# The first head's x and weights in pieces of four chunks, with five sums open in all banks of PSUM

## What was changed

The loads of the first head are cut along the 16 chunks into four pieces of four chunks: a piece of an x block is 128 rows of 2048 values, and one transfer brings the same four chunks of all five weights. The queue alternates x piece and weight piece for the first block. TensorE goes through a block piece by piece, and in each piece through the five projections, four matmuls each, so that five sums are open at a time; the 20 groups rotate through all eight banks of PSUM (`psS` and `psG`). The first scores wait for all twenty evictions of head 0, since they use the same banks. Head 0's matmuls move from `unit` to `first_piece`.

```diff
--- before.py
+++ after.py
@@ -54,9 +54,10 @@
             return [E(nc.semaphore(n)) for n in names]
 
 
-        sLAM, sXA, sXB, sXC, sXD = sems("sLAM", "sXA", "sXB", "sXC", "sXD")
-        sX = [sXA, sXB, sXC, sXD]
-        sW0 = sems(*[f"sW0{i}" for i in range(NM)])
+        sLAM = E(nc.semaphore("sLAM"))
+
+        sX = [sems(*[f"sX{tb}{p}" for p in range(4)]) for tb in range(NB)]
+        sW0 = sems(*[f"sW0{p}" for p in range(4)])
         sW = sems(*[f"sW{i}" for i in range(WSLOTS)])
 
 
@@ -88,6 +89,9 @@
         psS = [E(nc.psum_tensor(f"psS{i}", [128, 1024], F32)) for i in range(3)]
         psG = E(nc.psum_tensor("psG", [128, 1024], F32))
 
+        def bank(i):
+            return (psS + [psG])[i // 2][:, (i % 2) * 512:(i % 2) * 512 + 512]
+
 
         order = [("p", 0, g) for g in range(GPH)]
         for w in range(NB * H):
@@ -122,7 +126,7 @@
             qk = [A(nc.sbuf_tensor("qk0", [128, 4 * S], BF16))]
             vt = A(nc.sbuf_tensor("vt", [128, S], BF16))
             vv = [A(nc.sbuf_tensor("vv0", [128, NT, 128], BF16))]
-            with nc.sbuf_tensor("w0", [128, NM * 2048], BF16) as w0:
+            with nc.sbuf_tensor("w0", [128, NM, 2048], BF16) as w0:
                 pass
             sc_ = A(nc.sbuf_tensor("sc", [128, 3 * S], F32))
             e1 = A(nc.sbuf_tensor("e1", [128, 4 * S], BF16))
@@ -134,8 +138,10 @@
 
             @blk.gpsimd
             def _(g):
-                def w0load(i):
-                    g.dma_start(out=w0[:, i * 2048:(i + 1) * 2048], in_=w_d[i]).then_inc(sW0[i], 16)
+                def w0load(p):
+                    g.dma_start(out=w0[:, :, p * 512:(p + 1) * 512],
+                                in_=w_d[0:NM, :, p * 512:(p + 1) * 512].rearrange("m p c -> p m c"),
+                                ).then_inc(sW0[p], 16)
 
                 def wload(i):
                     if i >= NM + WSLOTS:
@@ -145,8 +151,9 @@
                     g.dma_start(out=wr[:, (i % WSLOTS) * 2048:(i % WSLOTS + 1) * 2048],
                                 in_=w_d[i]).then_inc(sW[i % WSLOTS], 16)
 
-                def xload(tb):
-                    g.dma_start(out=xw[:, tb * 8192:(tb + 1) * 8192], in_=xt_d[tb]).then_inc(sX[tb], 16)
+                def xload(tb, p):
+                    g.dma_start(out=xw[:, tb * 8192 + p * 2048:tb * 8192 + (p + 1) * 2048],
+                                in_=xt_d[tb, :, p * 2048:(p + 1) * 2048]).then_inc(sX[tb][p], 16)
 
                 def scale_maps(s):
                     h = s // NT
@@ -158,12 +165,12 @@
                     g.tensor_scalar(p, p, rr[:, (s % 4) * 2 + 1:(s % 4) * 2 + 2], neglam[:, h:h + 1],
                                     OP.mult, OP.mult).then_inc(sSC, 1)
 
-                w0load(0)
-                xload(0)
-                for i in range(1, NM):
-                    w0load(i)
+                for p in range(4):
+                    xload(0, p)
+                    w0load(p)
                 for tb in range(1, NB):
-                    xload(tb)
+                    for p in range(4):
+                        xload(tb, p)
                 for i in range(NM, NM + WSLOTS):
                     wload(i)
                 g.wait_ge(sNL, 1)
@@ -223,19 +230,12 @@
                     n = pos[("p", h, grp)]
                     i = NM * h + m
                     if c == 0:
-                        if h == 0:
-                            if tb == 0:
-                                te.wait_ge(sW0[m], 16)
-                            if m == 0:
-                                te.wait_ge(sX[tb], 16)
-                        elif tb == 0:
+                        if tb == 0:
                             te.wait_ge(sW[i % WSLOTS], 16 * ((i - NM) // WSLOTS + 1))
-                        if n >= 2:
-                            te.wait_ge(sGE, n - 1)
-                    wsrc = w0[:, m * 2048 + c * 128:m * 2048 + (c + 1) * 128] if h == 0 else \
-                        wr[:, (i % WSLOTS) * 2048 + c * 128:(i % WSLOTS) * 2048 + (c + 1) * 128]
+                        te.wait_ge(sGE, n - 1)
                     mm = te.matmul(
-                        psG[:, (n % 2) * 512:(n % 2) * 512 + 512], wsrc,
+                        psG[:, (n % 2) * 512:(n % 2) * 512 + 512],
+                        wr[:, (i % WSLOTS) * 2048 + c * 128:(i % WSLOTS) * 2048 + (c + 1) * 128],
                         xw[:, tb * 8192 + c * 512:tb * 8192 + (c + 1) * 512],
                         start=(c == 0), stop=(c == NC_ - 1))
                     if c == NC_ - 1:
@@ -249,7 +249,9 @@
                         te.wait_ge(sGE, pos_of(h, 2 * half + 1, 2 * a + 2) + 1)
                     if qt % 4 == 0:
                         te.wait_ge(sGE, pos_of(h, qt // 4, 2 * a + 1) + 1)
-                    if k >= 3:
+                    if k < 3:
+                        te.wait_ge(sGE, GPH)
+                    else:
                         te.wait_ge(sDR, k - 2)
                     q = qk[h % 2][:, 2 * a * S + qt * 128:2 * a * S + (qt + 1) * 128]
                     for n in range(2):
@@ -279,9 +281,26 @@
                     else:
                         pv(a, u % NC_)
 
+                def first_piece(tb, p, m):
+                    n = tb * NM + m
+                    if m == 0:
+                        te.wait_ge(sX[tb][p], 16)
+                        if tb == 0:
+                            te.wait_ge(sW0[p], 16)
+                    if p == 0 and n >= 8:
+                        te.wait_ge(sGE, n - 7)
+                    for c in range(4 * p, 4 * p + 4):
+                        mm = te.matmul(bank(n % 8), w0[:, m, c * 128:(c + 1) * 128],
+                                       xw[:, tb * 8192 + c * 512:tb * 8192 + (c + 1) * 512],
+                                       start=(c == 0), stop=(c == NC_ - 1))
+                    if p == 3:
+                        mm.then_inc(sG, 1)
+
+                for tb in range(NB):
+                    for p in range(4):
+                        for m in range(NM):
+                            first_piece(tb, p, m)
                 done = GPH * NC_
-                for u in range(done):
-                    unit(u)
                 for k in range(4 * NSTEP):
                     score(k // 4, k % 4)
                     upto = unit_limit(k)
@@ -296,7 +315,7 @@
             def _(sc):
                 def evac(n):
                     kind, a, grp = order[n]
-                    src = psG[:, (n % 2) * 512:(n % 2) * 512 + 512]
+                    src = bank(n % 8) if n < GPH else bank(6 + n % 2)
                     sc.wait_ge(sG, n + 1)
                     if kind == "v":
                         if a >= 2:
```

## What the kernel has to compute

```python
x = L0_attn_x                      # [8, 2048, 2048], one batch entry per core
# per head (16 heads of 128 columns), S = 2048 tokens
q1, k1, q2, k2, v = (heads(x @ w.T) for w in (q1_w, k1_w, q2_w, k2_w, v_w))
attn1 = softmax(q1 @ k1.T / sqrt(128));  attn2 = softmax(q2 @ k2.T / sqrt(128))
a = (attn1 - lam[h] * attn2) @ v
x = layernorm(x + concat(a) @ o_w.T)
q, in_scale = per_token_quant_int8(x)
x = layernorm(x + float16((q @ weight.T) * in_scale * w_scale + bias))
```

## Baseline

| | |
|---|---|
| time, median of 3 runs | 2481.11 us (2480.93 to 2483.36) |
| time of the profiled execution | 2479.16 us |
| its span, slowest core | 2477.6 us (all cores 2467.9 to 2477.6) |
| mean granted TensorE clock, by core | 0.960 to 0.964 |
| TensorE matmul busy | 2287.2 us, 92% of the span |
| VectorE busy | 2111.9 us, 85% |
| ScalarE, GpSimd busy | 1337.9 and 1330.5 us, 54% each |
| chain that ended last | TensorE 76%, VectorE 11%, issue 5%, DMA 3% |

### Its profile

How to read it: one execution, slowest core, us unless ns; L and a number is a source line. 1 busy time by engine, 2 the same in 40 slices (tenths; PEclk the granted TensorE clock), 3 DMA queues, 4 the chain that set the end, 5 groups by cost and what they waited for, 6 DMA issues and landing times.

```text
span 2477.6 us, 34897 instructions; the slowest of 8 cores (2467.9 to 2477.6 us)
## 1 busy us (share of the span) xinstructions
PE 2287.2 (92%) x10240; PEld 985.6 (40%) x10240; DVE 2111.9 (85%) x3185; ACT 1337.9 (54%) x1570; POOL 1330.5 (54%) x634
## 2 busy tenths in 40 slices
PE   5999999999999999999999999999965069999995
PEld 2444444444444444444444444444411024444442
DVE  0399999999999999999999999999998037777776
ACT  0367666676667666766667666766665011111111
POOL 1177777777777777777777777777767110000000
PEclk9999999999999999999999999999966589999997
DMA  9356656666566666566666766565544883434422
GB/s 155 64 99 106 115 98 112 110 109 107 103 113 107 107 105 110 99 115 114 102 110 101 116 103 110 99 117 102 97 79 85 146 278 104 109 103 118 129 77 69
DMA packets 687784, 272.83 MB, mean 110 GB/s; under 512 B 668400, under 2 KB 668400, under 8 KB 682736
## 3 DMA queue, kind: packets, MB, share of 16 engines
q1 hardware_dynamic: 670608, 201.38, 41.5%
q0 software_dynamic: 16992, 69.21, 16.8%
HBM read 148.91 MB, written 25.17 MB: 70 GB/s over the span
## 4 chain that ended last, share of the span: by engine, by line
PE 76%; DVE 11%; issue 5%; DMA 3%; another core or an unknown queue 2%; ACT 2%; DVEq 0%; SPq 0%; POOL 0%; ACTq 0%; POOLq 0%
PE psG L237 44%; PE psS L257 18%; PE psG L269 9%; PE psS L476 2%; DMA xw<-xT 2%; ACT dump L518 2%; DVE sc L354 2%; DMA oc<-osc 1%; PE psS L496 1%; DVE tf L607 1%; DVE xr L612 1%; DVE f L610 1%; PE psG L496 1%; DVE lv L588 1%
## 5 line engine op out<-in xcount | busy, mean ns | idle before, releaser
L324 ACT ACTIVATE e<-sc,mx 128x2048 bf16<-128x2048 f32 x512 | 1025.1, 2002 | 565.4 <-DVE sc L354 564.9
L237 PE MATMUL psG<-xw,wr 128*128 128x512 bf16 x4800 | 1183.2, 379 | 3.6 <-ACT qk L312 2.2
L155 POOL TENSOR_SCALAR e<-e,rr 128x2048 bf16<-128x2048 bf16 x256 | 503.6, 1967 | 601.9 <-DVE rr L361 601.9
L158 POOL TENSOR_SCALAR e<-e,rr,neglam 128x2048 bf16<-128x2048 bf16 x256 | 768.3, 3001 | 0.0
L354 DVE TENSOR_SCALAR_CACHE_REDUCE sc<-psS 128x1024 f32<-128x1024 f32 x512 | 619.4, 1210 | 101.7 <-PE psS L257 99.6
L237 PEld LDWEIGHTS psG<-xw,wr 128*128 128x128 bf16 x4800 | 457.4, 98 | 606.4 <-issue 81.0
L354 DVE TENSOR_SCALAR_CACHE_REDUCE sc<-psS,mx 128x1024 f32<-128x1024 f32 x512 | 654.4, 1278 | 33.8 <-PE psS L257 1.6
L257 PE MATMUL psS<-qk 128*128 128x512 bf16 x2048 | 626.7, 389 | 40.5 <-DVE sc L354 38.1
L366 DVE TENSOR_TENSOR e<-e 128x2048 bf16<-128x2048 bf16 x256 | 550.7, 2151 | 4.0 <-POOL e L158 4.0
L269 PE MATMUL psG<-dt,vv 128*128 128x512 bf16 x1024 | 268.9, 387 | 63.9 <-DMA dt<-e 61.3
L257 PEld LDWEIGHTS psS<-qk 128*128 128x128 bf16 x2048 | 196.8, 98 | 310.5 <-issue 86.8
(11 more groups left out here) (45 smaller groups left out, 673.9 us busy)
## 6 DMA issues: line engine op xcount, KB each, us to landing
wr<-wqkv POOLq DMA_DIRECT2D x75, 512.0 KB, 8.0
xr<-x SPq DMA_DIRECT2D x16, 1024.0 KB, 5.3
out<-xr SPq DMA_DIRECT2D x16, 1024.0 KB, 5.2
xw<-xT POOLq DMA_DIRECT2D x4, 2048.0 KB, 48.3
osc<-ot SPq DMA_DIRECT2D x64, 128.0 KB, 2.9
xw<-wo POOLq DMA_DIRECT2D x16, 512.0 KB, 27.7
oc<-osc SPq DMA_DIRECT2D x16, 512.0 KB, 6.9
wf<-wffn POOLq DMA_DIRECT2D x16, 512.0 KB, 18.0
```

Of the source, the lines that this page charges most:

```text
L155: g.tensor_scalar(p, p, rr[:, (s % 4) * 2:(s % 4) * 2 + 1], 1.0, OP.mult, OP.mult).then_inc(sSC, 1)
L158: g.tensor_scalar(p, p, rr[:, (s % 4) * 2 + 1:(s % 4) * 2 + 2], neglam[:, h:h + 1], OP.mult, OP.mult).then_inc(sSC, 1)
L237: mm = te.matmul(psG[:, (n % 2) * 512:(n % 2) * 512 + 512], wsrc, xw[:, tb * 8192 + c * 512:tb * 8192 + (c + 1) * 512], start=(c == 0), st ...
L324: sc.activation(out, sc_[:, (i % 3) * S:(i % 3 + 1) * S], AF.Exp, bias=mx[:, col:col + 1], scale=-1.0, accum_out=zs[:, (s % 4) * 2 + a:(s ...
```

## Measured

Change in run time: -0.32%.

The changed kernel takes 2473.65 us (median of 7 runs, 2472.88 to 2474.66) against 2481.8 us before; the ratio is 0.9968, with a 95% interval of 0.9955 to 0.998. That is 8.1 us less. The profiled execution took 2473.65 us itself, and its slowest core spans 2472.0 us.

The account below looks back on a forecast made before the run. Bound first by the load, then by TensorE: first block at 34 us, then 54 to 59 us of matmuls, stage end near 90 to 93 instead of 101.8 us; allowances leave 8.5 us saved, so 2472.5 us, range 2468 to 2478.

Parts of the forecast that it names:

- that wait and that clock: Before the second x block's matmuls: TensorE stands still 6.08 us, then runs matmuls 0.42 us apart instead of 0.22.
- When the first block lands: Head 0's loads: all five weights and the first x block, 4.72 MB at 161 GB/s from about 4.8 us, land at 34 us.
- weight rows of 1 KB: First head's weight pieces: rows of 1 KB instead of 4 KB, for which 2 us were allowed.
- Half clock for the last piece: First x block: a half clock after the gaps between pieces would cost the last piece up to 2.5 us.
- What is left to do after the load: Head 0's projections: the remaining 20 + 240 matmuls take 54 to 59 us, so the stage ends near 90 to 93 us.
- the scores' wait: End of head 0's projections: the first scores' new wait for all twenty evictions costs about 1 us.
- The 8.5 us of the sum: Head 0's loads and projections: the saving left of the 9 to 12 us after the allowances.
- That the saving reaches the end: Long middle: TensorE is busy 499.19 of 500 us, VectorE 490.39, both starting after this stage, so its saving reaches the end.
- The strongest way to the other side, slow short rows: First head's weights: 1 KB rows at a third of the rate give near 2502 us, at half about 2486; slower had chance 0.06.

## Looking back

### Why the prediction was right, and where it missed

**The cause of the gain.** In the kernel before, TensorE stood still until the whole second x block (block 1) had landed, and then ran its first matmuls at half clock. On the eight cores the wait was 4.67 to 6.38 us (mean 5.6) and the half clock cost 1.8 us. In the changed kernel x block 1 comes in pieces of 0.52 MB, TensorE uses each in all five sums, and neither is left. That is 7.4 us, and 0.8 us goes back in a new wait of the first scores for the last eviction, so block 0 left as before and pieces only from block 1 on should end the stage (the loads and projections of the first head, until VectorE's first eviction of scores) 6.6 us earlier: it did, by 6.7 us (94.71 against 101.40 us), and the kernel took 2475.8 us, 6.6 us less than before. With pieces in block 0 only it took 2485.2 us, 2.8 us more than before, though it too rotates through all eight banks. The full change took 2473.65 us.

**The prediction named that wait and that clock as the bound, and this held.** That TensorE's clock had fallen to its half level, 1.2 GHz, after the wait, was read from a spacing of 0.42 us instead of 0.22, and the trace has a granted clock of 0.50 there, from 46 to 52 us. With the wait filled by 23 useless matmuls and nothing else changed, the granted clock stayed at 1.00 (2.4 GHz) and the 240 matmuls behind the wait took 51.96 us instead of 53.80, which shows the half clock as a cost of its own. That kernel took 2480.1 us, 1.8 us less than before. The Trainium skill describes the same pattern in "TensorE: Matmul & The Clock Gate", section "HAM oscillation — how this bites in real kernels": waits for a DMA between batches of matmuls let the clock drop, so that the next batch starts cold. The traces agree.

**When the first block lands: mis-sized, and covered by an allowance.** The prediction had 34 us, from 4.72 MB at 161 GB/s, and allowed 2 us for weight rows of 1 KB. Measured are 35.2 to 37.6 us, mean 36.4 on the six cores that show a wait for it, so 2.4 us late. With the first head's weights stored so that a piece has rows of 2560 values instead of 512, the same bytes were there at 35.1 us: the short rows cost 1.3 us. The other 1.1 us no run here separates; the 34 us was an estimate, and may itself have been that much too early. The Trainium skill says in "Perfetto Trace Analysis", section "DMA Optimizations", that transfers under 2 KB have a significant overhead each. The direction agrees; the size here is small, 1.3 us on a load that ends at 36.4 us. The same section says of splitting transfers into smaller chunks that it "may allow some to start sooner", and may shorten the whole if the DMA engines are generally idle. Here they were not idle (a busy share of 0.99 from 60 to 70 us before the change), and the bytes did not come sooner (from 5 to 45 us 6.4 MB were written, 6.7 MB before the change, on average over the cores); the gain came from the matmuls that could start on the first piece.

**Half clock for the last piece: did not happen.** The prediction allowed up to 2.5 us. The half clock came one piece earlier: the third piece's 20 matmuls took 5.8 to 6.9 us instead of 4.48, after waits of 4.2 to 4.9 us. But that filled time until the fourth piece, which then found TensorE waiting 0.15 to 1.5 us and ran at full clock (24 matmuls in 5.34 us) on every core that shows it as a row of its own. The half clock sat where TensorE waited for data anyway.

**What is left to do after the load, and the scores' wait: right, at the edge.** 20 + 240 matmuls were put at 54 to 59 us; from 37.25 us the last one ends near 93.5 us on the slowest core, 56.3 us. The last matmul of the stage was to end at 90 to 93 us instead of 101.8: it ends at 91.5 to 93.9 us, on average at 92.8, and on four of the eight cores just after 93. The new wait was put at 1 us and is 0.82 us.

**The 8.5 us of the sum: closer than its working.** The prediction took 9 to 12 us from the earlier end of the last matmul and said that 8.5 us were left after its allowances (2 us for the short rows, up to 2.5 us for the half clock, 1 us for the scores' wait). Its 90 us had the 2 us in it already (34 + 54 + 2), its 93 us had not (34 + 59). So, taken off in full, the allowances leave 8.5 us of the 12, but only 3.5 us of the 9: the forecast stood on the most favourable end of its own sum. Measured over the eight cores, the last matmul ends 8.0 us earlier (92.8 against 100.8 us; the 101.8 us was the core with the latest end), and with the new wait of 0.82 us the stage wins 7.1 us. So the mechanism was right, and that the time moved by 8.1 us, so near the 8.5, is in part luck.

**That the saving reaches the end: right.** In the kernel before, the changed one and four variants of them, the time less the mean end of the stage is 2379.0 to 2381.0 us, while the end of the stage moves by 12 us. The stage won 7.1 us on average over the cores, the time 8.1 us; the extra 1 us is no more than the rest scatters.

**The strongest way to the other side, slow short rows: refuted in size.** It needed weights at half or a third of the rate. Between 10 and 40 us the transfers on the slowest core still write 142 to 171 GB/s, by stretches of 10 us. The predicted 2472.5 us was 1.2 us under the measured time.

**What the prediction did not see** is that the two halves of the change, pieces in block 0 and pieces from block 1 on, are worth so different amounts. Its sum ran through the load of the first block; but in block 0 TensorE has to wait for the last piece in any case (36.4 us plus 4.5 us for 20 matmuls is 40.9 us), and the kernel before, which started at 22.0 us with whole loads and took 19.4 us, ended that block at 41.4 us. So the pieces of block 0 win 0.5 us at that point, and 0.4 us at the end of the stage. Between the times of the two kernels the difference is 1.5 to 1.9 us, and what it has beyond the 0.4 us stays open.

### What to carry to other kernels

When an engine that bounds a kernel waits for its second load, cut that load, and check by a sum whether cutting the first one helps too: here it moved the end of the first block's matmuls by only 0.5 us. If the load is cut along the summed dimension, keep a sum open for each output that uses the piece; with one sum at a time the same pieces made this kernel 3.3 us slower than before. Add to a TensorE wait the half clock after it, here 1.8 us on a wait of 5.6.

### What the runs showed of the hardware

Whether the clock falls in a wait isn't told by the length of the last wait alone. In the kernel whose weight pieces have rows of 2560 values, core 7 waited 3.13 us for the fourth piece and went on at full clock:

```profile
36.22 5.34 PE L292 MATMUL psS<-xw,w 128*128 128x512 bf16 x24 [3.13 <-DMA w<-wfirst]
```

Core 4, in the same execution, waited only 2.31 us and went on at half clock at first (granted clock 0.50 from 36 to 38 us). Its timeline:

```profile
28.52 4.48 PE L292 MATMUL psS<-xw,w 128*128 128x512 bf16 x19 [1.96 <-DMA w<-wfirst]
...
35.31 7.03 PE L292 MATMUL psS<-xw,w 128*128 128x512 bf16 x24 [2.31 <-DMA w<-wfirst]
```

Cutting only block 0 made the second, uncut block arrive at 47.6 to 51.7 us instead of 46.4 to 47.4, on average 2.2 us later for the same bytes. Between 25 and 35 us the transfers write 159 GB/s there against 179 before the change, on average over the cores. The rows of 1 KB may be about 1.3 us of it, as they are in the changed kernel; the rest was not taken apart.
